# A four-layer graph network on one core: loads in another order, and the later layers' weight products behind graph 0's first logits

**Profile.** One profiled execution on the slowest core, in us unless ns is written; L12 is line 12 of the kernel. 1 busy time (PEld: TensorE's weight loads), 2 busy tenths in 40 slices (PEclk: granted clock), 3 DMA queues, 4 the chain that ended last, 5 costly groups with the idle time before them and its releaser, 6 DMA issues.

```text
span 1193.9 us, 22874 instructions
## 1 busy us (share of the span) xinstructions
PE 1136.0 (95%) x8000; PEld 1018.5 (85%) x8000; DVE 926.7 (78%) x2248; ACT 829.2 (69%) x1312; POOL 494.1 (41%) x252
## 2 busy tenths in 40 slices
PE   7999999999999999989999999999999999999997
PEld 6787898889878988978898888789988998878987
DVE  5976697877668989866687776779998676668886
ACT  1766586676457987856676675567997874457897
POOL 5840014980010499991105960011599990001000
PEclk9999999999999999999999999999999999999999
DMA  9100300100312001000300101230011000000001
GB/s 304 52 1 1 142 1 1 36 1 2 141 49 94 2 19 54 1 2 1 142 1 1 37 1 40 103 139 4 1 37 36 1 2 1 1 1 1 1 2 36
DMA packets 30222, 44.53 MB, mean 37 GB/s; under 512 B 3360, under 2 KB 21920, under 8 KB 30112
## 3 DMA queue, kind: packets, MB, share of 16 engines
q1 hardware_dynamic: 27696, 42.48, 10.0%
q10 hardware_dynamic: 2416, 0.59, 0.2%
HBM read 38.87 MB, written 4.19 MB: 36 GB/s over the span
## 4 chain that ended last, share of the span: by engine, by line
PE 66%; DVE 10%; ACT 6%; issue 5%; POOL 4%; DVEq 0%; ACTq 0%; POOLq 0%
PE psum L678 21%; PE psum L695 13%; PE psum L551 9%; PE psum L556 7%; PE psum L558 6%; PE psum L557 6%; PE psum L628 3%; DVE scores L982 3%; POOL mask L1109 2%; ACT scores L790 2%; POOL edges L1114 2%; ACT scores L797 1%; ACT turned L803 1%; DVE stats L907 1%; DVE turned L996 1%
## 5 line engine op out<-in xcount | busy, mean ns | idle before, releaser
L678 PE MATMUL psum<-vals,turned 128*128 128x129 f32 x3072 | 422.7, 283 | 17.0 <-DVE turned L996 7.5
L678 PEld LDWEIGHTS psum<-vals,turned 128*128 128x128 f32 x3072 | 372.5, 192 | 24.6 <-DVE turned L996 9.2
L982 DVE CUSTOM_DVE_ANT_0 scores<-psum,mask 128x1024 f32<-128x1024 f32 x192 | 233.5, 1217 | 33.5 <-PE psum L551 19.9
L1101 POOL TENSOR_SCALAR rstd<-mean_var 128x4 f32<-128x4 f32 x64 | 14.1, 221 | 515.3 <-DVE mean_var L913 495.5
L797 ACT ACTIVATE scores<-scores,shift_by 128x1024 f32<-128x1024 f32 x192 | 218.8, 1144 | 6.2 <-DVE shift_by L989 4.9
L1109 POOL TENSOR_SCALAR mask<-adj_in 128x1024 bf16<-128x1024 int32 x55 | 204.2, 3714 | 39.2 <-DVE scores L982 35.1
L1114 POOL TENSOR_SCALAR edges<-adj_in 128x1024 fp32r<-128x1024 int32 x53 | 194.9, 3697 | 2.0 <-DVE mask L894 1.5
L551 PE MATMUL psum<-ident_r,scores_r 128*128 128x128 f32 x1536 | 187.5, 253 | 7.5 <-ACT scores L797 6.1
L803 ACT ACTIVATE turned<-psum 128x512 f32<-128x512 f32 x270 | 155.2, 590 | 48.1 <-PE psum L551 46.6
L551 PEld LDWEIGHTS psum<-ident_r,scores_r 128*128 128x128 f32 x1536 | 155.4, 140 | 17.3 <-ACT scores L797 7.4
L790 ACT ACTIVATE scores<-scores,s_col 128x1025 f32<-128x1025 f32 x128 | 146.6, 1145 | 32.8 <-DVE scores L982 28.6
(11 more groups left out here) (142 smaller groups left out, 1956.0 us busy)
## 6 DMA issues: line engine op xcount, KB each, us to landing
adj_in<-in_adj SPq DMA_DIRECT2D x32, 1024.0 KB, 9.0
xs<-in_x SPq DMA_DIRECT2D x16, 256.0 KB, 3.2
out_x<-h_nat SPq DMA_DIRECT2D x16, 256.0 KB, 2.4
raw_w_hh<-in_L_gnn_w_hh SPq DMA_DIRECT2D x1, 192.0 KB, 7.8
raw_w_ih<-in_L_gnn_w_ih ACTq DMA_DIRECT2D x1, 192.0 KB, 8.0
raw_weight<-in_L_gnn_weight SPq DMA_DIRECT2D x1, 192.0 KB, 7.9
raw_W<-in_L_gnn_W ACTq DMA_DIRECT2D x2, 64.0 KB, 6.0
w_vals<-in_L_gnn_W ACTq DMA_DIRECT2D x2, 64.0 KB, 9.1
```

The costliest lines, as they stand in the source:

```text
L678: m = pe.matmul(acc(k, L, t), tile_of(turned_of(k, L, t), i), vals[k][:, i, 0:VW], start=t % 2 == 0 and i == 0, stop=i == T - 1, skip_grou ...
L982: dve.tensor_tensor_reduce(scores_of(k, L, t), logit.rearrange("p b n -> p (b n)"), mask[k][:, t, :], 1.0, LOWEST, ALU.add, ALU.max, top_o ...
```

**Starting point.**

- median of 3 runs: 1197.04 us (1195.72 to 1197.95)
- the profiled execution: 1195.69 us, span 1193.9 us
- TensorE matmul busy: 1136.0 us (95%)
- VectorE busy: 926.7 us (78%)
- ScalarE busy: 829.2 us (69%)
- GpSimd busy: 494.1 us (41%)
- mean granted TensorE clock: 0.995
- chain that ended last: TensorE 66%, VectorE 10%, ScalarE 6%, issue 5%

**Task.**

```python
h = relu(layernorm(x)); x = x + att0(h, adj)    # L0
h = relu(layernorm(x)); x = x + gru(h, adj)     # L1
h = relu(layernorm(x)); x = x + att2(h, adj)    # L2
h = relu(layernorm(x)); x = x + att3(h, adj)    # L3

def att0(feat, adj):
    h = feat @ W
    logits = (h @ a_1).T + h @ a_2 + (h @ a_12) @ h.T
    e = where(adj > 0, leaky_relu(logits, 0.2), -9e15)
    return elu(feat @ W_1 + (softmax(e) @ feat) @ W_2)

def gru(h, adj):                                # three rounds
    for i in range(3):
        m = h @ weight[i]
        aggr = A.T @ m                          # A = adj != 0
        h = gru_cell(aggr, h, w_ih, w_hh, b_ih, b_hh)
    return h

def att2(h, adj):                               # att3: the same with a bias and leaky_relu
    Wh = h @ W
    e = (Wh @ a1)[:, None] + (Wh @ a2)[None, :]
    return elu(softmax(where(adj > 0, e, -9e15)) @ Wh)
```

**Modification.** The loads of `W_2` and `W_1` get a list and a semaphore of their own (`loads_v`), issued by SyncE behind graph 0's x. The rest of `loads_b` goes one third to ScalarE and two thirds to SyncE, and graph 0's adjacency loads go behind them (`EARLY` keeps x alone). att0's `vals` waits on `loads_v` and no longer on all weights. `q_hi` of graph 0 waits for `v0` alone; graph 1's, which writes over the raw weights, waits for `v23` and `W3` too, and the first `gate_out` also waits for the three `w_hh`. The scheduler's numbers change: priorities of graphs and setup, the surcharge on VectorE for steps that ScalarE could take, the divisor for identity products, and the planned landing times.

```diff
-        loaded_a, loaded_b = sem("loaded_a"), sem("loaded_b")
+        loaded_a, loaded_v, loaded_b = sem("loaded_a"), sem("loaded_v"), sem("loaded_b")
...
+        loads_v = [(w_vals[:, 0, 0:D], p0["W_2"]), (w0_1[:], p0["W_1"])]
         loads_b = [
-            (w_vals[:, 0, 0:D], p0["W_2"]), (w0_1[:], p0["W_1"]), (raw["W2"][:], p2["W"]), (raw["W3"][:], p3["W_w"]),
+            (raw["W2"][:], p2["W"]), (raw["W3"][:], p3["W_w"]),
...
-        WARM_GAP, WARM_SHARE, WARM_COST = 1.5, 0.7, 0.08
-        HEAD_START = (1057, 263, 391, 115, 172, 157, 85, 75)
-        SETUP_LEAD = 1304.0
-        DVE_PRICE = 0.36
+        WARM_GAP, WARM_SHARE, WARM_COST = 1.5, 0.7, 0.113
+        HEAD_START = (180, 90, 184, 43, 117, 20, 95, 83)
+        SETUP_LEAD = 98.0
+        DVE_PRICE = 0.15
...
-                    step("q_hi", k, h, after=[("q", k, h), ("setup_out", "v0"), ("setup_out", "v23")])
+                    step("q_hi", k, h, after=[("q", k, h), ("setup_out", "v0")] + [("setup_out", "v23"), ("setup_out", "W3")] * (k == 1))
...
-                                 + [("setup_out", "wg_in", i) for i in range(GRU_LAYERS)])
+                                 + [("setup_out", "wg_in", i) for i in range(GRU_LAYERS)] + [("setup_out", "w_hh", i) for i in range(3)])
...
-        LANDED = {("setup", "W0T"): 5.5, ("load_adj", 0, 0): 2.5, ("load_adj", 0, 2): 8.0}
-        LANDED |= {name: 13.0 for name in needs if name[0].startswith("setup") and name[1] in ("bias", "W3", "W2T", "w_hh", "w_ih", "weight")}
-        EARLY = [("load_x", 0, h) for h in range(H)] + [("load_adj", 0, c) for c in range(2)]
+        LANDED = {("setup", "W0T"): 6.5, **{("load_adj", 0, c): 7.0 for c in range(PARTS)}}
+        LANDED |= {name: 24.0 for name in needs if name[0].startswith("setup") and name[1] in ("bias", "W3", "W2T", "w_hh", "w_ih", "weight")}
+        EARLY = [("load_x", 0, h) for h in range(H)]
...
-            free = {"PE": 3.0, "DVE": 1.0, "ACT": 9.0, "POOL": 3.0, "SP": 0.7}
+            free = {"PE": 3.0, "DVE": 1.0, "ACT": 6.5, "POOL": 3.0, "SP": 0.7}
...
             def do_vals(k, L, g):
-                if k < 2 and g == 0:
-                    pe.wait_ge(loaded_b, 16 * len(loads_b))
+                if k < 2:
+                    pe.wait_ge(*((loaded_v, 16 * len(loads_v)) if L == "att0" else (loaded_b, 16 * len(loads_b))))
                     for what in (("v0",) if L == "att0" else ("v23", "W3")):
                         pe.wait_ge(*made("setup_out", what))
...
-            for dst, src in loads_b[0::2]:
+            for dst, src in loads_b[0::3]:
                 act.dma_start(dst, src).then_inc(loaded_b, 16)
...
                     act.wait_ge(*made("setup_out", "v0"))
+                if k == 1:
                     act.wait_ge(*made("setup_out", "v23"))
+                    act.wait_ge(*made("setup_out", "W3"))
...
                         act.wait_ge(*made("setup_out", "wg_in", i))
+                    for i in range(3):
+                        act.wait_ge(*made("setup_out", "w_hh", i))
...
-            for dst, src in loads_b[1::2]:
-                sp.dma_start(dst, src).then_inc(loaded_b, 16)
+            for dst, src in loads_v:
+                sp.dma_start(dst, src).then_inc(loaded_v, 16)
+            for i, (dst, src) in enumerate(loads_b):
+                if i % 3:
+                    sp.dma_start(dst, src).then_inc(loaded_b, 16)
```

**Outcome.** About level: a run takes 0.29% more time than it did.

| | before | after |
|---|---|---|
| median | 1197.22 us (1194.13 to 1200.68, 20 runs) | 1200.19 us (1196.33 to 1204.97, 20 runs) |
| ratio after / before | | 1.0029, 95% interval 1.0018 to 1.0041 |
| profiled execution | 1195.69 us, span 1193.9 | 1201.29 us, span 1199.5 |
| mean granted TensorE clock, profiled execution | 0.995 | 0.986 |
| TensorE busy; of that identity products | 1136.0 us; 28.9 | 1139.8 us; 26.4 |

The change makes the kernel 0.29% slower. The last three rows split the 5.6 us between the two profiled spans: the same real matmuls are 6.2 us longer busy, idle time adds 1.8, and identity products give back 2.4. Idle time and identity products together, which is all that TensorE waits, are 86.7 us before and 86.1 after: the loss lies in real matmuls that take longer.

What follows compares the result with a forecast made beforehand. TensorE was taken to bound the kernel, busy 1136 of 1194 us. An earlier start (-11 us) and moved work paid on VectorE (+4.5) gave about -6.5 us: 1190.5 us, range 1179 to 1202.

Steps and rivals of the forecast that it cites:

- the rest: The other 1150 us, reordered by the changed priorities with TensorE already nearly full: counted as nothing, only a wide range.
- the start: From launch to graph 0's first logits: 32.2 to about 21 or 22 us, counted as -11 us.
- the way from graph 0's first turn on TensorE to the logits: Setup products for later layers leave this chain on TensorE and VectorE: about 8 us come out.
- the turn was to come 3 us sooner: Without adjacency ahead of the small weights, x's second statistics and W0T can start about 3 us sooner.
- a first mask at 19 us: About 14 more SyncE issues ahead of the adjacency: first mask near 19 us instead of 15.3, still before needed.
- The payment: Moved weight work on VectorE beside masks, edges and first maxima, where it was full: 4 to 5 us paid back.
- the 7 us of moved weight work: VectorE's cost of the moved work: 3 x 1.11 us wg_in, 3 x 0.57 w_hh, some 2 us copies.
- The feared opposite: Both graphs reach VectorE-heavy stages together, TensorE's 51 us later idle grow by a third: 1207 us; slower given 0.19.

**Why the prediction was wrong.**

The forecast was 1190.5 us, 6.5 us faster: 11 us from an earlier start, 4.5 us of it paid back by work moved into a full VectorE, and nothing for the new order of the rest. The kernel came out 3.0 us slower (1200.19 for 1197.22). Two steps failed: the rest was put at nothing, and there the lower clock cost about 5 us; and the start was put at 11 us, of which 5 to 6 came and nothing was left at 100 us.

**Main cause: TensorE runs longer at its lower clock level.** In the profiled executions TensorE's idle time and the identity products that fill its waits are together 86.7 us before and 86.1 after; the other matmuls, 7796 in both, are busy 1107.2 and 1113.4 us. Mean granted clock over the executions is 0.9941 before and 0.9872 after. Within one kernel each 0.001 goes with 0.70 us (before) or 0.75 us (after), so the 0.0069 are worth about 5 us (an estimate), more than the whole loss. At one clock the change is a gain: at 0.993 two executions of after took 1196.3 and 1196.4 us, six of before 1198.0 to 1199.7. That the clock causes the time and doesn't only go with it was shown by changing the number of identity products, with every order of real work as it was: 85 more gave a mean clock of 0.9935, real matmuls 7.4 us shorter and 1197.65 us; none of the 178 behind the start gave 0.9802 and 1204.61 us, although TensorE then had 21.7 us less to do. More of them win back only 2.5 of the 5 us, since they take TensorE's time too (10.5 us for the 85).

Why the clock is lower has two sides. The kernel before holds its clock with 204 identity products, no more than the 199 of after; but from 900 to 1150 us TensorE's idle time and identity products are 9.6 us before and 17.6 after, so the new order waits more there. And the new planning divisor (0.113 for 0.08) put about 30% fewer identity products into this order than the old one would have: 199 for 284. The Trainium skill's page "TensorE: Matmul & The Clock Gate" (Part 1, What's actually happening) says that "the default state is throttled, and activity releases the throttle". The trace agrees as far as it goes, since TensorE was busy 1.14 and 0.83 us of two 2 us stretches when the clock fell to 0.50.

**The start: 11 us were counted, 5 to 6 came.** The first logits were forecast for 21 to 22 us and came at 25.9 (before 32.2), the first maxima at 29.2 us instead of before's 34.35. Of the two parts of the 11 us, the way from graph 0's first turn on TensorE to the logits was to get 8 us shorter and got 5.4 shorter (10.4 us for 15.8), and the turn was to come 3 us sooner and came 0.9 sooner (15.5 us). The step that failed is that only the products for later layers were taken out of the chain, and what stood next in VectorE's order was not looked at: graph 1's first statistics, whose load is issued at 9.55 us, behind all the weights. VectorE stood 6.17 us for it, with graph 0's finished inputs behind. With those statistics moved later in VectorE's order, and nothing else, the kernel took 1197.11 us, 3.1 us less. The forecast of a first mask at 19 us was near for the transfer (with VectorE free of that stand, GpSimd's first mask starts at 19.0 us), but "before it is needed" was wrong: with the statistics moved the turn starts at 9.4 us and `q` at 15.0, VectorE then stands 3.1 us for its own first chunk of adjacency and TensorE 4.0 us behind it, and the first logits come only at 23.0.

**The payment: 4 to 5 us were counted, 6 were paid, and not where it was said.** Graph 0's first result is stored at 225.1 us, before the change at 224.5. A count of the main matmuls by a time, each kind at the spacing of its starts in the timelines (0.229 us for 512 columns, 0.12 for plain fp32 of 128 to 130, 0.078 for a transpose), gives an estimate, good to about 0.6 us, of TensorE's lead over before in its own work:

| at (us) | 30 | 60 | 100 | 225 | 600 | 900 | 1150 |
|---|---|---|---|---|---|---|---|
| after, as it is | +5.5 | +2.4 | -0.5 | -1.0 | +2.1 | +12.3 | -3.9 |
| with more identity products | +5.5 | +2.4 | -0.2 | -0.3 | +1.7 | +11.6 | -0.8 |
| with the statistics moved | +7.6 | +5.2 | +3.6 | +3.3 | +6.1 | +16.7 | +0.7 |

The lead of the start is gone by 100 us, with the clock at 1.00 in both kernels; with the statistics moved the payment is 4.0 us, as forecast. The reason given was that the 7 us of moved weight work fall beside the first maxima, where VectorE is full. But 5 of these 7 us, the splits of the gated layer's weights, run from 76 to 83 us, behind the first maxima and partly where VectorE is no longer full (4.88 of 10 us busy from 80 to 90). Half of the lead goes before that, from 30 to 60 us, and what VectorE has more of there are masks: 8.3 us for 4.5 before. They wait for the adjacency, whose loads the change put behind the weights. That these masks make the payment is read from the rows and was not tested alone. What moving the statistics gives (2.1 us at 30, 4.1 at 100) stays at 4.0 to 4.6 us to 1150.

**The rest: counted as nothing, and it held the largest terms.** The new order is ahead by some 12 us of TensorE work at 900 us and behind at 1150. In that stretch of 250 us:

| us | before | after | more identity products | none behind the start |
|---|---|---|---|---|
| mean granted clock | 1.00 | 0.96 | 1.00 | 0.96 |
| main matmuls done, by the count above | 236.7 | 220.4 | 224.3 | 220.7 |
| TensorE idle | 4.9 | 9.7 | 8.9 | 17.1 |
| identity products | 4.6 | 7.9 | 12.7 | 0.0 |
| what is left of 250 | 3.8 | 12.0 | 4.1 | 12.2 |

What is left follows the clock: 4 us at 1.00, 12 at 0.96. So 8 of the 16 us that the change loses here are the clock. The other 8, idle time and identity products that fill it, are there with the clock up as well; the rows show them, but why this order leaves more waits in the last two graphs was not isolated. The feared opposite, that TensorE's idle time grows by a third (1207 us), did not happen: behind the first 30 us it went from 51.2 to 49.0 us.

**What adds up.** With both repairs, the statistics later and the old divisor, the kernel took 1193.83 us, 0.9969 of before (0.9955 to 0.9984): faster than before, and 6.4 us below the change as it was. Of the 9.5 us between forecast (6.5 faster) and result (3.0 slower) the clock makes about 5 by its slope and the stand at the start 3.1 by the edit that takes it away. The remaining 1 to 2 are within what the intervals leave open; a payment larger than counted would fit them, but no run shows it alone.

**Neither half of the change is the culprit alone.** The new loads with the scheduler's old numbers took 1213.1 us, the old loads with the new priorities 1232.0, both with the new waits. The priorities fit the loads they were set for; the order of the whole run depends on both, and an estimate from the first 40 us says nothing about terms of that size.

**What to carry to other kernels.**

- When an order of work is changed, read the in-order queue of the engine at the start line by line: an early instruction that waits for a late load holds all that stands behind it (6.2 us here), and the cure is a single place in the order.
- When a change touches the waits of TensorE, or the filler in them, compare the mean granted clock of many executions before comparing times, and read times at equal clock: here the lower clock turned a gain of about 2 us into a loss of 3.
- When loads are put back, ask where the work that waits for them will land. Here the adjacency came later, VectorE did 3.8 us more of masks in a stretch where it was already busy 99%, and a lead of 5.5 us was gone by 100 us.

**What the runs showed of the hardware.**

- Executions of one kernel had mean clocks from 0.983 to 0.993 and times 8.6 us apart, on one line. The page "TensorE: Matmul & The Clock Gate" of the Trainium skill (Terms) prices such stretches as their time multiplied by the share of the clock that is missing. By it 0.001 of mean clock would be 1.2 us in 1200, an estimate from the page's rule; measured were 0.70 to 0.75 us, so here some 60% of that price is paid, and the measurement decides. That other engines set the pace for part of such a stretch would fit; it was not tested.
- Filler pays: 85 more identity products, 0.12 us each, took 10.5 us more of TensorE's time and gave back 7.4 us of real work and 8 us of idle time.
